# Both masked copies of a tile's first tap issued ahead of the tile's branch, in the fourth layer of a convolution chain

## The chip, the cores and the metric

One core of a Trainium2 chip runs the whole program. The metric is device time in microseconds (us), the median over the runs of a kernel. Engines: TensorE (PE), VectorE (DVE), ScalarE (ACT), GpSimd (POOL) and SyncE (SP, which here issues DMAs); DVEq is DVE's instruction sequencer.

## What is computed

Four residual layers on x of shape (8, 32, 128, 128), float32: `x = x + layer(group_norm(x))`, with each channel its own group. The change lies in the fourth, called layer 3, a modulated deformable 3x3 convolution followed by batch norm and ReLU:

```python
off_out = _conv2d(x, w_off, b_off)
o1, o2, m = jnp.split(off_out, 3, axis=1)
...
sampled = _bilinear_gather(x, py, px) * mask[:, None]
out = jnp.einsum('bckhw,ock->bohw', sampled, weight.reshape(...)) + bias
...
return jax.nn.relu(y)
```

For each of the 9 taps and each pixel, the value is read at a position moved by an offset that the layer computes itself, from four neighbouring pixels, and the nine sampled images are multiplied with the weights and added up.

## The kernel before

Layer 3 works on the 8 images as two halves (g = 0, 1) of four images by 32 channels on the 128 partitions, and each half as 16 tiles of 8 rows (1024 pixels), so there are 32 tiles with 9 taps each. As long as no offset is longer than one pixel, a tile takes the near path: the four neighbours are then the tap's centre pixel, one row or column neighbour, and the diagonal one, on the side that the offset's sign says. Otherwise it takes the far path, which sums over a window.

The near path goes, for each tap k of tile n:

- ACT (`base`, L1556) copies shifted rows of the image into slot k % 3 of the array D, two taps ahead.
- PE (`encode`, L1677, line L1680) spreads the signs of the offsets as byte codes into PSUM, also ahead.
- DVE (`pick_across`, L1477) waits for both, does a one-column copy (L1480), and with a masked copy (L1481) takes the other column neighbours where the sign in x says so. `pick_down` (L1485) drains (L1486), does a masked copy for the sign in y (L1488), and drains with the signal `picked` (L1491). Then L1521 multiplies the centre pixel with its weight, which PE (`centre`, L1667 to L1675, line L1669) has spread into PSUM.
- POOL waits for `picked` and for the maps of weights, and makes the other three products (L1389).
- SP (`fan_out`, L1318) sends the maps of weights to all channels, 12 DMAs of 128 KB for a tap, each group after the product that frees its buffer.
- PE (`mix`, L1683, line L1688) multiplies the four products with the weights, each after its own signal, then encodes tap k + 2 (after `picked` of tap k + 1), then does a piece of the offsets' convolution for a later tile (L1662).

The order on DVE is written out by hand. `tile` (L1524) is a branch on the register `far_away`, with the far path first in memory and the near path behind it. Behind both come the signal `tile_done` (L1530), for which SP's `keep` (12 small DMAs of 36 KB in each tile, L1296) waits, and `begin_tile` (L1500) for the next tile: it copies the rows of the image into XT (L1504) and runs `pick_across` for tap 0. So tap 0's first masked copy is issued ahead of the next tile's branch, and its second one behind it. The tiles of a half are tile 0, a loop of 7 turns with two tiles each (L1540), and tile 15:

```python
            def near_tile(g, t, n, first, more):
                for k in range(K):
                    if k:
                        ...
                        pick_across(k, n)
                        ...
                    pick_down(k)
                    beside(g, t, n, k, first, more)
```

A tile whose beginning is followed by the loop's branch back meets two branches in a row, that of the loop (L1540) and its own (L1526); this holds for the first tile of each turn but the first turn's.

Of the kernel before, what the change touches and what calls it, by code (L numbers as in the profile page):

```python
# [444 lines left out]
def window(nc, dve, far, farf, fari, index, h0, tap):  # L445

    top = far[0:1, :]
    nc.vector.tensor_scalar(farf[:, 0:1], top, float(H), None, ALU.min)
    dve.drain()
    nc.vector.tensor_copy(fari[:, 0:1], farf[:, 0:1])  # L450
    dve.drain()
    nc.vector.tensor_copy(farf[:, 1:2], fari[:, 0:1])
    dve.drain()
    nc.vector.tensor_tensor(farf[:, 2:3], farf[:, 1:2], farf[:, 0:1], ALU.is_lt)
    dve.drain()
    nc.vector.tensor_tensor(farf[:, 3:4], farf[:, 1:2], farf[:, 2:3], ALU.add)
    dve.drain()
    nc.vector.tensor_scalar(farf[:, 3:4], farf[:, 3:4], float(tap), float(H), ALU.add, ALU.min)
    dve.drain()
    nc.vector.tensor_tensor(fari[:, 0:1], farf[:, 3:4], index[0:1, 0, bass.ds(h0 + IDX0 + RO, 1)], ALU.min)  # L460
    nc.vector.tensor_tensor(fari[:, 2:3], farf[:, 3:4], index[0:1, 1, bass.ds(h0 + IDX0 - H, 1)], ALU.min)
    nc.vector.tensor_copy(fari[:, 1:4:2], farf[:, 3:4].to_broadcast([1, 2]))
    dve.drain()
    return [dve.value_load(fari[0:1, n:n + 1], min_val=0, max_val=H) for n in range(4)]
# [747 lines left out]
def layer3_sample(nc, arena, psum, stats, a, x3, raw):  # L1212
# [27 lines left out]
    tick, still = carve(1), carve(1)  # L1240
# [27 lines left out]
    def window_of(base, offset, dims):  # L1268

        return bass.AP(tensor=base.tensor, offset=base.offset + offset, ap=[list(base.ap[0])] + [list(d) for d in dims])  # L1270

    with ExitStack() as held:
# [134 lines left out]
        def _(dve):  # L1407
# [20 lines left out]
            def find_signs(n):  # L1428
                if n is not None:
                    dve.wait_ge(coded, n * K + K)  # L1430
                nc.vector.tensor_scalar(signs[0:MR], NEXT[0:MR, :], 0.0, None, ALU.is_gt)
                dve.drain().then_inc(signed, 1)
# [8 lines left out]
            def beside(g, t, n, k, first, more):  # L1441
                if k == 1 and not first:
                    leave(g, t - 1)
                if k == 4 and more:
                    measure(n + 1)

            def far_tile(g, t, n, h0, first, more):

                dve.wait_ge(off_in, (n + 1) * OFFS)
                dve.wait_ge(normed, (g + 1) * PARTS)  # L1450
                for k in range(K):
                    N = n * K + k
                    dve.wait_ge(based, N + 1)
                    nc.vector.tensor_copy(tick, still).then_inc(picked, 1)
                    beside(g, t, n, k, first, more)
                    if k == K - 1 and more:
                        find_signs(n)
                    dve.wait_ge(a00_in, N + 1)
                    dve.wait_ge(prod, 3 * N + 9)
                    nc.vector.tensor_copy(tick, still)  # L1460
                    reach = window(nc, dve, mine, farf, fari, index, h0, 1)
                    scratch = [Dv[:, k % 3, q, :, 0:W] for q in (P0, XYP, XP, YP)]
                    window_tap(nc, dve, reach, k, OFF, index, IMG, h0, h0 * PW + (TOP * PW + 1), scratch)
                    dve.drain().then_inc(p0_ready, 1)
                if more:
                    find_far(n + 1)
                    dve.reg_load(far_away, flag)

            def slot(k, q):

                return (k % 3 * 4 + q) * DP

            def centre_of(k):

                return 1 + (2 + k // 3 - 1) * PW + 1 + k % 3 - 1

            def pick_across(k, n):  # L1477
                dve.wait_ge(based, n * K + k + 1)
                dve.wait_ge(coded, n * K + k + 1)
                nc.vector.tensor_copy(tick, still)  # L1480
                nc.vector.copy_predicated(window_of(D, slot(k, XYP), ((DP, 3), (PW, RO), (1, W))),  # L1481
                                          sign_x.unsqueeze(1).to_broadcast([P, 3, RO, W]),
                                          window_of(XT, centre_of(k) - PW + 1, ((PW, 3), (PW, RO), (1, W))))

            def pick_down(k):  # L1485
                dve.drain()  # L1486
                to_row_below = XT.offset + centre_of(k) + PW - D.offset - slot(k, UP)
                nc.vector.copy_predicated(window_of(D, slot(k, XYP), ((3 * DP, 2), (PW, RO), (1, W))),  # L1488
                                          sign_y.unsqueeze(1).to_broadcast([P, 2, RO, W]),
                                          window_of(D, slot(k, UP), ((to_row_below, 2), (PW, RO), (1, W))))  # L1490
                dve.drain().then_inc(picked, 1)  # L1491

            def find_far(n):
                dve.wait_ge(far_ready, 16 * (n + 1))
                nc.vector.tensor_reduce(mine[0:1, :], reach_row, AX.X, ALU.max)
                dve.drain()
                nc.vector.tensor_scalar(flag, mine[0:1, :], 1.0, None, ALU.is_gt)
                dve.drain()

            def begin_tile(g, t, n):  # L1500
                dve.wait_ge(normed, (g + 1) * PARTS)
                start = nc.s_assert_within(t * (RO * PW) + ((TOP - 2) * PW - 1), 0, (H + TOP) * PW)
                dve.drain()
                nc.vector.tensor_copy(XT, IMG[:, bass.ds(start, XTN)])  # L1504
                dve.drain()
                pick_across(0, n)

            def near_tile(g, t, n, first, more):
                for k in range(K):
                    if k:  # L1510
                        if k == K - 1 and more:
                            find_far(n + 1)
                        pick_across(k, n)
                        if k == K - 1 and more:
                            dve.reg_load(far_away, flag)
                    pick_down(k)
                    beside(g, t, n, k, first, more)
                    if k == K - 1 and more:
                        find_signs(n)
                    dve.wait_ge(a00_in, n * K + k + 1)  # L1520
                    nc.vector.tensor_tensor(Dv[:, k % 3, P0, :, 0:W], window_of(XT, centre_of(k), ((PW, RO), (1, W))), A00,  # L1521
                                            ALU.mult).then_inc(p0_ready, 1)

            def tile(g, t, first=False, more=True):  # L1524
                n = g * STEPS + t
                with dve.If_ne(far_away, 0):  # L1526
                    far_tile(g, t, n, t * RO, first, more)
                with dve.Else():
                    near_tile(g, t, n, first, more)
                dve.sem_inc(tile_done, 1)  # L1530
                if more:
                    begin_tile(g, t + 1, n + 1)
            for g in range(G):
                measure(g * STEPS)
                find_signs(None)
                find_far(g * STEPS)
                dve.reg_load(far_away, flag)
                begin_tile(g, 0, g * STEPS)
                tile(g, 0, first=True)
                with dve.Fori(0, STEPS // 2 - 1) as i:  # L1540
                    for odd in range(2):
                        tile(g, i * 2 + (1 + odd))
                tile(g, STEPS - 1, more=False)
                dve.sem_inc(half_done, 1)
                leave(g, STEPS - 1)
# [391 lines left out]
```

## Time and profile before

| | |
|---|---|
| median of 3 runs | 5517.88 us (5512.16 to 5519.65) |
| profiled execution | 5525.14 us, with a span of 5523.1 us |
| mean granted clock of TensorE | 0.89 |
| busy share of the span | PE 77%, DVE 68%, POOL 56%, ACT 37% |
| layer 3's tiles in the span | about 2670 to 5366 us |

The span runs from the first to the last recorded instruction of the profiled execution. A busy time counts instructions that work; branches, waits and drains of a sequencer are not counted. In the lists of groups the number behind the bar is the busy time of all, then the mean of one in ns, then the idle time of the engine just in front of them and what ended it; "issue" is idle time that ended with nothing that the profile shows. Ends of matmuls are modelled. Windows give the busy time of each engine in a stretch, the granted clock of TensorE (1.00 is 2.4 GHz, 0.50 is 1.2 GHz) and the busy share of the 16 DMA engines.

### The profile page before, as it was taken

What the parts mean: (1) busy time and instruction counts of PE and PEld (TensorE: products, weight loads), DVE (VectorE), ACT (ScalarE), POOL (GpSimd) and SP (SyncE); (2) the same over time, 40 slices, a digit from 0 to 9 for tenths busy, and PEclk for the clock granted to TensorE, in tenths of its full rate; (3) what the DMA queues carried; (4) which work ended last, traced back from release to release, by engine and by line L of the source; (5) the groups of instructions that cost most, each with busy time, mean ns of one, the idle gap of its engine ahead of it and who ended that gap; (6) DMA issues with size and microseconds to landing.
All of it is one profiled execution on the core that took longest, in us unless ns stands there. A gap on an engine that the chain in (4) does not pass through costs nothing. (4 is left out here: it accounts for less than half of the span.)

```text
span 5523.1 us, 78027 instructions
## 1 busy us (share of the span) xinstructions
PE 4260.3 (77%) x28232; PEld 1661.1 (30%) x28232; DVE 3744.2 (68%) x3299; ACT 2063.9 (37%) x1594; POOL 3067.9 (56%) x1380
## 2 busy tenths in 40 slices
PE   2789956777767699463798888898789889999870
PEld 0233312222222488342222222232222222222220
DVE  8262448484848321684598888898759888889872
ACT  0111143444444244000454444545344445454432
POOL 1000036272726111784587877888658788888870
PEclk9899978888888899786899999999889999999985
DMA  1050331414140455565587888888778788888779
GB/s 71 1 183 1 116 66 31 93 26 99 19 105 1 123 152 148 179 216 178 134 210 194 207 204 197 201 204 202 187 173 207 191 201 204 200 204 202 195 183 354
DMA packets 336522, 836.87 MB, mean 152 GB/s; under 512 B 94856, under 2 KB 127880, under 8 KB 322824
## 3 DMA queue, kind: packets, MB, share of 16 engines
q1 hardware_dynamic: 271240, 672.59, 48.2%
q10 hardware_dynamic: 48256, 92.85, 6.1%
q0 software_dynamic: 16640, 67.12, 4.3%
q8 instruction: 140, 2.29, 0.2%
q14 instruction: 246, 2.02, 0.1%
HBM read 658.17 MB, written 131.60 MB: 143 GB/s over the span
## 5 line engine op out<-in xcount | busy, mean ns | idle before, releaser
L1389 POOL TENSOR_TENSOR arena<-arena 128x1024 f32<-128x1024 f32 x864 | 1904.5, 2231 | 510.5 <-DVEq L1491 389.1
L157 PE MATMUL psum<-arena 64*64 64x512 f32 x11520 | 1312.4, 614 | 540.6 <-ACTq L815 190.3
L1565 ACT ACTIVATE arena<-arena 128x3072 f32 (+1 forms) x288 | 798.1, 2771 | 1225.9 <-PE psum L1688 1020.8
L1688 PE MATMUL psum<-arena 64*64 64x512 f32 x9216 | 1146.6, 623 | 105.1 <-POOL arena L1389 98.0
L1481 DVE COPY_PREDICATED arena<-psum,arena 128x3072 f32<-128x3072 uint8 x288 | 1067.1, 3705 | 0.0
L157 PEld LDWEIGHTS psum<-arena 64*64 64x64 f32 x11520 | 459.1, 138 | 1393.0 <-issue 1034.8
L1488 DVE COPY_PREDICATED arena<-psum,arena 128x2048 f32<-128x2048 uint8 x288 | 723.1, 2511 | 110.9 <-issue 90.3
L1662 PE MATMUL psum<-arena 128*109 (+1 forms) x1152 | 568.7, 626 | 91.0 <-ACT arena L1637 83.8
L1669 PE MATMUL psum<-arena 36*128 36x512 f32 x1152 | 596.6, 639 | 44.3 <-POOLq L1379 22.3
L1688 PEld LDWEIGHTS psum<-arena 64*64 64x64 f32 x9216 | 323.2, 137 | 896.8 <-issue 895.6
L1521 DVE TENSOR_TENSOR arena<-arena,psum 128x1024 f32<-128x1024 f32 x288 | 351.5, 1220 | 37.3 <-PE psum L1669 4.4
L585 POOL MEMSET arena<- 128x1152 f32 x1 | 1.1, 1057 | 672.6 <-POOLq L191 672.6
L1669 PEld LDWEIGHTS psum<-arena 36*128 36x128 f32 x1152 | 199.9, 193 | 408.4 <-issue 322.9
L1135 PE MATMUL psum<-arena 64*64 64x256 f32 x3072 | 204.4, 432 | 147.1 <-issue 105.0
L1048 POOL TENSOR_TENSOR arena<-arena 128x2048 f32<-128x2048 f32 x64 | 287.4, 4529 | 41.8 <-DMA arena<-hartley 26.6
L1662 PEld LDWEIGHTS psum<-arena 128*109 128x109 f32 x1152 | 210.1, 184 | 328.8 <-issue 287.1
L1680 PE MATMUL psum<-arena 109*128 109x512 bf16 x576 | 183.1, 401 | 159.9 <-DVEq L1491 156.1
L1568 ACT ACTIVATE arena<-arena 128x1024 f32 (+1 forms) x288 | 300.5, 1044 | 0.0
L601 POOL TENSOR_TENSOR arena<-arena 128x1024 f32<-128x1024 f32 x32 | 75.8, 2369 | 366.6 <-DVEq L692 366.3
L348 ACT ACTIVATE arena<-psum,arena 128x1024 f32<-128x1024 f32 x64 | 76.9, 1208 | 540.2 <-PE psum L157 352.4
L324 DVE TENSOR_TENSOR arena<-arena 128x512 f32<-128x512 f32 x64 | 41.4, 689 | 330.6 <-ACT arena L348 330.6
L923 DVE TENSOR_SCALAR arena<-arena 128x128 f32<-128x128 f32 x256 | 68.4, 341 | 258.3 <-DMA arena<-x 249.3
(147 smaller groups left out, 4121.0 us busy)
## 6 DMA issues: line engine op xcount, KB each, us to landing
arena<-corners SPq DMA_DIRECT2D x3456, 128.0 KB, 3.8
arena<-x SPq DMA_DIRECT2D x48, 1024.0 KB, 15.8
x<-arena ACTq DMA_DIRECT2D x128, 256.0 KB, 4.2
hartley<-arena POOLq DMA_DIRECT2D x64, 512.0 KB, 4.5
arena<-hartley SPq DMA_DIRECT2D x32, 1024.0 KB, 7.8
arena<-arena ACTq DMA_DIRECT2D x192, 144.0 KB
arena<-in_x SPq DMA_DIRECT2D x8, 2048.0 KB, 9.2
arena<-in_x SPq DMA_DIRECT2D x32, 512.0 KB, 4.0
```

Of the source, the lines that this page charges most:

```text
L157: last = nc.tensor.matmul(out(i, j), weights(i, j, t), source(i, j, t // 3, t % 3), start=(t == 0), stop=(t == K - 1), tile_position=(i * ...
L1048: last = nc.gpsimd.tensor_tensor(MOD[:, s, m].rearrange("p g (h w) -> p (g h) w", w=W), SD[:, s, m // 2].rearrange("p g (h w) -> p (g h) w ...
L1135: last = nc.tensor.matmul(pv[e * HP:(e + 1) * HP, U % SLOTS, i], wrow[part, U % AHEAD, e, m, j * HP:(j + 1) * HP], src[part, :, row * W:(r ...
L1389: nc.gpsimd.tensor_tensor(d[:, q], d[:, q], tap[:, m], ALU.mult).then_inc(prod, 1)
L1481: nc.vector.copy_predicated(window_of(D, slot(k, XYP), ((DP, 3), (PW, RO), (1, W))), sign_x.unsqueeze(1).to_broadcast([P, 3, RO, W]), wind ...
L1488: nc.vector.copy_predicated(window_of(D, slot(k, XYP), ((3 * DP, 2), (PW, RO), (1, W))), sign_y.unsqueeze(1).to_broadcast([P, 2, RO, W]), ...
L1521: nc.vector.tensor_tensor(Dv[:, k % 3, P0, :, 0:W], window_of(XT, centre_of(k), ((PW, RO), (1, W))), A00, ALU.mult).then_inc(p0_ready, 1)
L1565: nc.scalar.activation(Dv[:, s, XYP:UP + 1, :, 0:W], shifted(1, ((PW, 3), (PW, RO), (1, W))), ACT.Identity)
L1568: nc.scalar.activation(Dv[:, s, YP, :, 0:W], window_of(IMG[:, bass.ds(start, (RO + 2) * PW)], 0, ((PW, RO), (1, W))), ACT.Identity).then_i ...
L1662: last = nc.tensor.matmul(out, woff[:, j], bordered[:, bass.ds(t * RO + half * (RO // 2) + j // 3, RO // 2), j % 3:j % 3 + W], start=(j == ...
L1669: return nc.tensor.matmul(out, sel[rows, k], src[rows, half * BANK:(half + 1) * BANK], start=True, stop=True)
L1688: last = nc.tensor.matmul(mixed[e * HP:(e + 1) * HP, p], wd[rows, k], Dv[rows, k % 3, q, e * (RO // 2):(e + 1) * (RO // 2), 0:W], start=st ...
```

## The change

`pick_down(0)`, that is the drain, the second masked copy and the drain with the signal, moves from the near path into `begin_tile`, right behind `pick_across(0, n)`. The near path calls `pick_down` for the taps from 1 on. Because the signal `picked` of tap 0 is now given ahead of the branch on either path, the far path leaves out its own for tap 0.

```diff
@@ far_tile
                     dve.wait_ge(based, N + 1)
-                    nc.vector.tensor_copy(tick, still).then_inc(picked, 1)
+                    if k:
+                        nc.vector.tensor_copy(tick, still).then_inc(picked, 1)
                     beside(g, t, n, k, first, more)
@@ begin_tile
                 pick_across(0, n)
+                pick_down(0)
 
@@ near_tile
                         if k == K - 1 and more:
                             dve.reg_load(far_away, flag)
-                    pick_down(k)
+                        pick_down(k)
                     beside(g, t, n, k, first, more)
```

## Rows read from the trace of the kernel before

**Rows 1.** Windows: busy us of each engine, granted clock, DMA share, GB/s.

```profile
3000.00:3500.00 500.00, 448.62 (x2306) 143.57 (x2310) 442.15 (x263) 241.40 (x146) 407.13 (x184) 0.96 0.84 200
```

**Rows 2.** Groups of DVE from 2650 to 5400 us.

```profile
L1481 DVE COPY_PREDICATED arena<-psum,arena 128x3072 f32<-128x3072 uint8 x288 | 1067.1, 3705 | 0.0
L1488 DVE COPY_PREDICATED arena<-psum,arena 128x2048 f32<-128x2048 uint8 x288 | 723.1, 2511 | 110.9 <-issue 90.3
...
L1480 DVE COPY arena<-arena 128x1 f32<-128x1 f32 x288 | 43.1, 150 | 137.6 <-PE psum L1680 129.2 <-issue 6.8
```

**Rows 3.** Timeline of DVE, a loop-back tile: start, length, line, idle time before.

```profile
3083.75 3.75 DVE L1481 COPY_PREDICATED arena<-psum,arena 128x3072 f32<-128x3072 uint8 x1
3094.31 2.46 DVE L1488 COPY_PREDICATED arena<-psum,arena 128x2048 f32<-128x2048 uint8 x1 [6.81 <-issue]
3097.00 1.22 DVE L1521 TENSOR_TENSOR arena<-arena,psum 128x1024 f32<-128x1024 f32 x1 [0.24 <-issue]
```

**Rows 4.** Sequencer records of that tile by line: durations in ns, first and last start.

```profile
L1540 DVEq COMPARE_BRANCH  x1: 63/63/63, 3083.8 to 3083.8; - x1
...
L1526 DVEq COMPARE_BRANCH  x1: 56/56/56, 3087.7 to 3087.7; - x1
...
L1486 DVEq DRAIN  x1: 269/269/269, 3094.0 to 3094.0; - x1
...
L1491 DVEq DRAIN  x1: 2460/2460/2460, 3094.3 to 3094.3; - x1
```

**Rows 5.** Timeline of DVE and sequencer records, a plain tile of the first half.

```profile
3167.92 3.72 DVE L1481 COPY_PREDICATED arena<-psum,arena 128x3072 f32<-128x3072 uint8 x1
...
3174.32 1.22 DVE L1521 TENSOR_TENSOR arena<-arena,psum 128x1024 f32<-128x1024 f32 x1
...
L1526 DVEq COMPARE_BRANCH  x1: 63/63/63, 3167.9 to 3167.9; - x1
...
L1486 DVEq DRAIN  x1: 985/985/985, 3170.7 to 3170.7; - x1
```

**Rows 6.** Windows as in rows 1: loop-back tile, plain tile, plain tile of the second half.

```profile
3087.75:3093.75 6.00, 1.26 (x12) 0.33 (x8) 0.00 (x0) 4.59 (x3) 0.00 (x0) 0.79 1.06 234
3093.75:3099.75 6.00, 2.90 (x5) 1.36 (x6) 5.20 (x4) 0.13 (x1) 2.88 (x2) 0.50 0.33 67
...
3167.92:3169.92 2.00, 2.00 (x8) 0.58 (x10) 2.00 (x2) 1.36 (x2) 2.00 (x2) 1.00 0.02 4
...
3173.92:3177.92 4.00, 3.64 (x9) 1.48 (x10) 3.87 (x4) 4.00 (x3) 3.47 (x2) 1.00 0.93 203
...
4389.38:4393.88 4.50, 4.50 (x32) 1.49 (x34) 3.74 (x2) 1.28 (x2) 3.88 (x2) 1.00 0.66 204
4395.68:4399.68 4.00, 3.11 (x8) 1.29 (x9) 3.88 (x4) 3.82 (x3) 2.94 (x2) 1.00 0.40 87
```

**Rows 7.** Timeline of DVE, second half: a plain tile and two loop-back tiles.

```profile
4311.87 2.46 DVE L1488 COPY_PREDICATED arena<-psum,arena 128x2048 f32<-128x2048 uint8 x1 [8.05 <-issue]
...
4394.01 2.47 DVE L1488 COPY_PREDICATED arena<-psum,arena 128x2048 f32<-128x2048 uint8 x1 [0.89 <-issue]
...
4971.68 2.47 DVE L1488 COPY_PREDICATED arena<-psum,arena 128x2048 f32<-128x2048 uint8 x1 [5.31 <-issue]
```

**Rows 8.** Waits of L1480 in 2842:3907 and 4221:5288 (us, times); timelines of DVE, POOL.

```profile
  PE psum L1680: 39.9, 37
...
  PE psum L1680: 45.4, 37
...
3156.94 0.15 DVE L1480 COPY arena<-arena 128x1 f32<-128x1 f32 x1 [1.00 <-PE psum L1680]
...
3690.76 2.17 POOL L1389 TENSOR_TENSOR arena<-arena 128x1024 f32<-128x1024 f32 x1 [2.71 <-DMA arena<-corners]
...
3893.85 0.15 DVE L1480 COPY arena<-arena 128x1 f32<-128x1 f32 x1 [5.21 <-PE psum L1680]
...
4328.97 0.15 DVE L1480 COPY arena<-arena 128x1 f32<-128x1 f32 x1 [4.04 <-PE psum L1680]
```

## The prediction

> **What bounds the kernel now.** I first read busy time in a stretch in the middle of layer 3 [rows 1]: VectorE (DVE) works 442 of 500 us, TensorE 449, GpSimd 407. TensorE's number includes modelled ends, so I followed DVE. Its groups over layer 3 [rows 2] show 288 pairs of masked copies, L1481 (3.71 us) and L1488 (2.51 us), one pair for each of 9 taps of 32 tiles, and two kinds of idle time: 90.3 us in front of L1488, put down to "issue", and 129.2 us in front of L1480, which waits until TensorE has written the codes of a tap (L1680). The reader is to see that 90.3 us wait for no other engine.
>
> The timeline of DVE shows where they lie: between the two copies of a tile's first tap only [rows 3]. The sequencer's records in between [rows 4] name the cause. L1481 starts at 3083.75; the loop's branch (L1540) is taken at 3083.8, and the next instruction (L1526, the tile's branch) comes at 3087.7; that is taken too, and the next (L1486's drain) comes at 3094.0. So two taken branches stall the sequencer 3.9 and 6.3 us; L1481, already issued, covers the first 3.7 us of them, and 6.8 stay visible. A tile entered without the loop's branch ("plain") has one taken branch, 2.8 us (3167.9 to 3170.7), all of it under L1481 [rows 5]. Of 32 tiles 12 are loop-back tiles, 14 plain ones, and 6 stand at the ends of the two halves (first, second and last of each).
>
> How long a stall is goes with the DMA traffic of that moment [rows 6]: 2.8 us where the 16 engines are 0.02 busy, 4.5 where 0.66 (the plain tiles of the second half: 3.74 of L1481 + 0.89 idle - 0.14 [rows 7]), 6.3 for the tile's branch of a loop-back tile where 1.06. The traffic has a pattern in each tile: in a loop-back tile 1.06 until 10 us after L1481's start, then a lull of 0.33 for 6 us [rows 6], in which SP issues the small transfers of `keep`.
>
> The Trainium skill (Runtime: NRT & Kernel Launch, Instruction fetch mechanics) says that a taken branch to a page not in the window waits until that page has come by DMA; this agrees with a stall that grows with the traffic.
>
> **The change, part by part.** *Removed:* the copy with signal of far_tile's tap 0. All 288 L1488 ran, so that path never runs here: 0. *Moved in front of the branch:* L1486's drain, L1488, and L1491's drain with the signal `picked`. No DMA is issued by these. They pass two things on DVE's queue, the loop's branch and the tile's branch; `tile_done`, for which SP waits, stands ahead of them as before.
>
> *What the branch now stands behind.* L1491's drain starts at 3094.3 and takes 2460 ns; the next instruction starts after its end, 3096.8 [rows 3, 4], so a drain holds the sequencer. With the change, both branches are reached only when both copies are done, 6.3 us after L1481's start (3.71 + 2.51 and two gaps [rows 2]). Nothing of DVE's own covers the stall any more, and what is queued behind it is L1521 of tap 0. I call X the time from the start of L1481 to that of L1521 in tap 0: X after = 6.3 + stall + 0.2.
>
> *The stalls after.* They begin 6.3 us later, so they meet other traffic. The loop's branch (+6.4 to +10) lies in full traffic as now: 3.9. The tile's branch of a loop-back tile then starts at +10, in the lull (0.33): bounds are 2.8 and 6.3; I take 3.9, between 2.8 at 0.02 and 4.5 at 0.66 with some room, as a loop-back tile fetches twice in a row. A plain tile of the first half goes the other way: its stall moves from idle engines to a share of 0.93, bounds 2.8 and 6.3, taken 3.9, nearest to the 4.5 at 0.66 but with the lull coming. A plain tile of the second half goes from 0.66 to 0.40: 3.5, bounds 2.8 and 4.5.
>
> - Loop-back, first half (6): X now 13.25 in [rows 3], 13.7 on the six; after 6.3 + 3.9 + 3.9 + 0.2 = 14.3: +0.6 each, +4.
> - Loop-back, second half (6): four have X near 11.4 (3.74 + 5.31 + 2.7 = 11.75 in [rows 7]), two 14.2 (8.05 idle); after about 14.0: +2.6 x 4, 0 x 2, together +10.
> - Plain, first half (7): X now 6.4 [rows 5], after 10.4: +3.9 x 7 = +27.
> - Plain, second half (7): now 7.2, after 10.0: +2.8 x 7 = +20.
>
> That is +61 us on DVE's own path.
>
> *What comes out of later waits.* `picked` of tap 0 now rises 6.5 us after L1481's start instead of 13.1, so in a loop-back tile TensorE does tap 1's encode and the next convolution and centre matmuls inside the stall, where it now idles, and GpSimd starts its products earlier. Today TensorE resumes only after L1491 and at a clock of 0.50 [rows 6], and DVE then waits for the codes at taps 2 and 3, up to 4.04 us. In plain tiles of the first half the wait is at tap 4 and comes from GpSimd, which waits for map transfers [rows 8]; those land at their own time, and DVE asks 3.9 us later. The stretches of 13 tiles hold 39.9 and 45.4 us of these waits [rows 8]. Not removable is about 1.0 us at tap 8 of each tile, between two short reductions, and once 5.21, where TensorE itself stalls: 17.5 and 13.5 us. The rest, 22.4 and 31.9, I take as gone: -54. The six end tiles hold the other 43.9 of the 129.2 us, more than six stalls of 4 us; I count them as 0.
>
> Sum: +61 - 54 = +7 us. The profiled execution took 5525.14 us around a span of 5523.1, 0.13% over the median of 5517.88; set on the median, 5525.
>
> A second rule would speak of a much larger gain: the Trainium skill (Advanced Engine Details and Errata, Control Flow Timing) gives about 108 ns for a compare-and-branch. By it the stall after would be 0.1 to 0.2 us, which is the last rival.
>
> **The rivals.**
> - *Slower: the stall does not shorten in the lull.* If it goes by its own two fetches rather than by traffic, loop-back tiles keep X now less 3.0, which is 10.7 (first half), 8.4 and 11.2 (second), and plain tiles have 4.5: 2.9 x 6 + 0.9 x 4 + 3.4 x 2 + 1.0 x 7 + 0.6 x 7 = +39, so 5564. For it: a plain tile's stall at 0.66 is 4.5 although its traffic is not full. Against: 2.8 wherever the engines idle. It decides from 0.35 us more in each loop-back tile than I took. 0.24.
> - *Slower: a new wait for codes.* TensorE's idle time moves behind the centre matmuls: once tap 1's centre is done it waits for L1521, which ends at about +15.5 in loop-back tiles. If its clock falls there, as it does now after the idle stretch, taps 2 and 3 are late again; at half of the 4.04, 2 x 12 = +24: 5549. Against: this idle time is shorter than today's, which runs from about 3089.0 (1.26 of work after 3087.75 [rows 6]) to 3096.8. 0.12.
> - *Faster: short stalls.* At 2.8 each, loop-back tiles win 2.2 x 12, plain ones 1.1 x 7 and 0.7 x 7: -39, 5486; since +6.4 to +10 is not idle, about two thirds, 5500. 0.20.
> - *The change does more than I think: the drain does not hold the branch.* Then both copies cover the stall: 2.5 x 12 + 0.9 x 7 = -36 from today, and -54: 5428. Against: [rows 3, 4]. 0.01.
> - *The stall is not the branch's.* If a taken branch itself costs next to nothing and the gap belongs to the copy behind it, the 90.3 us and the 54 us go: 5374. Against: in [rows 4] nothing but the branch stands between 3087.7 and 3094.0. 0.01.
>
> **How the numbers follow.** Likeliest, 0.42: cost and cover nearly cancel, 5525. A measurement of this kernel can tell about 0.2%, 11 us. Faster: 0.20 + 0.01 + 0.01 = 0.22; slower: 0.24 + 0.12 = 0.36; within: 0.42. Both signs hold most of the chance together; the likeliest case alone runs from 5508 to 5529. The range, 5495 to 5578, takes in the first two rivals with half of their waits kept and most of the third; it leaves out the far end of the third, the last two, and the case in which no later wait shrinks (+61, with long stalls +100).
>
> **What would show it.** Right: the idle time in front of L1488 gone, and in its place idle time with "issue" in front of L1521 at tap 0, near 8 us in loop-back tiles and 3.5 to 4 in plain ones, some 160 us in all; GpSimd's and TensorE's waits for L1491 shorter at tap 0, longer at tap 1; codes waits on L1480 down from 129 to about 60. Wrong: the idle time in front of L1521 over 200 us or under 115 (the stalls), codes waits still near 100 (the cover), or a gap that is visible nowhere (the drain).

## The result and the profile after

The changed kernel takes 5560.69 us (median of 4 runs, 5557.71 to 5564.63), the kernel before beside it 5515.02 (4 runs, 5501.4 to 5519.65). The ratio is 1.0087, with a 95% interval of 1.0068 to 1.0107: slower by 0.9%. The time lies in the range given, but the likeliest case, no change, did not come. The profiled execution took 5564.63 us around a span of 5562.3. Of all executions below only one is left out of its ratio, a slow one of 9862.38 us among the twelve of the kernel with drain and signal both behind the branch.

All line numbers from here on are those of the kernel named. In the changed kernel the one-column copy is L1481, the first masked copy L1482, the second one L1489, the drain with `picked` L1492, the product with the centre L1523, the tile's branch L1528 and the loop's L1542. On TensorE, encode is L1682, centre L1671, mix L1690 and the offsets' convolution L1664.

The costliest groups on the page of the changed kernel:

```profile
L1389 POOL TENSOR_TENSOR arena<-arena 128x1024 f32<-128x1024 f32 x864 | 1902.9, 2232 | 559.0 <-DVEq L1492 486.7
...
L1690 PE MATMUL psum<-arena 64*64 64x512 f32 x9216 | 1185.9, 644 | 75.7 <-POOL arena L1389 70.4
...
L1671 PE MATMUL psum<-arena 36*128 36x512 f32 x1152 | 621.4, 662 | 169.1 <-DVE arena L1523 145.6
L1489 DVE COPY_PREDICATED arena<-psum,arena 128x2048 f32<-128x2048 uint8 x288 | 724.0, 2514 | 22.4
...
L1523 DVE TENSOR_TENSOR arena<-arena,psum 128x1024 f32<-128x1024 f32 x288 | 351.6, 1221 | 198.3 <-issue 169.0
...
L1682 PE MATMUL psum<-arena 109*128 109x512 bf16 x576 | 176.9, 389 | 77.3 <-DVEq L1492 77.0
```

Beside [rows 2], the 90.3 us of "issue" in front of the second masked copy are gone, and 169.0 us of it stand in front of the product. The work itself (723.1 us then, 724.0 now for the second copy) has not changed.

The groups of TensorE and GpSimd in layer 3 of the kernel before (2650 to 5400 us), for the lines that answer to L1682, L1671, L1690 and L1389 above:

```profile
L1680 PE MATMUL psum<-arena 109*128 109x512 bf16 x576 | 183.1, 401 | 159.9 <-DVEq L1491 156.1 <-DVEq L1432 3.9
L1669 PE MATMUL psum<-arena 36*128 36x512 f32 x1152 | 596.6, 639 | 44.3 <-POOLq L1379 22.3 <-DVE arena L1521 21.1
L1688 PE MATMUL psum<-arena 64*64 64x512 f32 x9216 | 1146.6, 623 | 105.1 <-POOL arena L1389 98.0 <-issue 4.9 <-DVE arena L1521 1.6
L1389 POOL TENSOR_TENSOR arena<-arena 128x1024 f32<-128x1024 f32 x864 | 1904.5, 2231 | 510.5 <-DVEq L1491 389.1 <-DMA arena<-corners 92.4 <-issue 26.0
```

These are the rows to compare first. Encode's wait for `picked` fell from 156.1 to 77.0 us, as an earlier signal should make it. But centre's wait for the product rose from 21.1 to 145.6. TensorE's two waits together grew from 177 to 223 us, and its wait for GpSimd's products in front of mix fell from 98.0 to 70.4: its idle time was not filled, most of it moved one step down its queue. GpSimd's wait for the copies grew as well, by 98 us; its idle time as a whole grew by 49 (510.5 to 559.0), as its wait for the maps shrank.

What DVE still waits for codes stands in three answers on the one-column copy L1481: its group in layer 3, then the part of each stretch of 13 tiles (2839.2 to 3923 and 4240 to 5320 us), in us and times:

```profile
L1481 DVE COPY arena<-arena 128x1 f32<-128x1 f32 x288 | 43.1, 150 | 118.4 <-PE psum L1682 108.2 <-issue 9.5
...
  PE psum L1682: 34.4, 36
...
  PE psum L1682: 28.9, 33
```

Against 129.2, 39.9 and 45.4 [rows 2, 8] that is 21 us less in all, 22 in the two stretches.

The same two kinds of tile as in [rows 3 to 5], first the loop-back tile, with DVE's timeline and the sequencer's records:

```profile
3086.39 3.73 DVE L1482 COPY_PREDICATED arena<-psum,arena 128x3072 f32<-128x3072 uint8 x1
3090.19 2.48 DVE L1489 COPY_PREDICATED arena<-psum,arena 128x2048 f32<-128x2048 uint8 x1
3101.39 1.22 DVE L1523 TENSOR_TENSOR arena<-arena,psum 128x1024 f32<-128x1024 f32 x1 [8.72 <-issue]
```

```profile
L1492 DVEq DRAIN  x1: 2487/2487/2487, 3090.2 to 3090.2; - x1
...
L1542 DVEq COMPARE_BRANCH  x1: 62/62/62, 3092.8 to 3092.8; - x1
...
L1528 DVEq COMPARE_BRANCH  x1: 56/56/56, 3097.5 to 3097.5; - x1
```

The drain holds the sequencer until 3092.7, the loop's branch comes at 3092.8, the tile's branch 4.7 us later, and the product 3.9 us after that. Nothing covers any of it: 8.72 us idle.

The plain tile, on DVE and TensorE:

```profile
3172.25 3.73 DVE L1482 COPY_PREDICATED arena<-psum,arena 128x3072 f32<-128x3072 uint8 x1
3176.06 2.48 DVE L1489 COPY_PREDICATED arena<-psum,arena 128x2048 f32<-128x2048 uint8 x1
3183.29 1.22 DVE L1523 TENSOR_TENSOR arena<-arena,psum 128x1024 f32<-128x1024 f32 x1 [4.75 <-issue]
...
3202.40 0.15 DVE L1481 COPY arena<-arena 128x1 f32<-128x1 f32 x1 [0.91 <-PE psum L1682]
```

```profile
3178.63 0.61 PE L1682 MATMUL psum<-arena 109*128 109x512 bf16 x2 [1.11 <-DVEq L1492]
3179.07 1.88 PE L1664 MATMUL psum<-arena 128*109 x4
3184.57 3.78 PE L1671 MATMUL psum<-arena 36*128 36x512 f32 x4 [3.62 <-DVE arena L1523]
3188.28 4.86 PE L1690 MATMUL psum<-arena 64*64 64x512 f32 x32
3193.07 0.61 PE L1682 MATMUL psum<-arena 109*128 109x512 bf16 x2
3193.51 2.74 PE L1664 MATMUL psum<-arena 128*109 x6
```

Encode of tap 1 and four matmuls of the convolution run inside the stall, as the prediction said. Then TensorE stands still for 3.62 us, since centre of tap 1 waits for the product of tap 0, and that is behind the branch. When it resumes, centre takes 3.78 us where four of these matmuls take 1.98 a few us later. Windows of that tile (PE, PEld, DVE, ACT, POOL busy, granted clock, DMA share, GB/s), and two of the loop-back tile ahead of them:

```profile
3092.75:3097.50 4.75, 2.33 (x6) 0.81 (x6) 0.00 (x0) 3.77 (x3) 4.72 (x3) 1.00 0.72 148
3097.50:3101.39 3.89, 0.00 (x0) 0.00 (x0) 0.00 (x1) 0.00 (x0) 1.73 (x1) 0.64 0.28 54
...
3180.98:3184.55 3.57, 0.00 (x0) 0.00 (x0) 1.26 (x3) 1.40 (x2) 3.57 (x2) 0.91 0.47 88
3184.55:3190.75 6.20, 6.18 (x16) 1.97 (x20) 6.13 (x3) 0.00 (x0) 0.71 (x1) 0.50 0.25 58
3190.75:3196.00 5.25, 5.25 (x32) 1.73 (x24) 4.73 (x6) 2.63 (x1) 5.13 (x3) 1.00 1.01 240
```

The granted clock is 0.50 (1.2 GHz) for 6.2 us after the idle stretch. In the kernel before, the plain tile stayed at 1.00 there [rows 6]. So the plain tile has gained what, in the rows of before, only loop-back tiles had, an idle TensorE followed by half clock, and a wait for codes at tap 3 (3202.40).

The balance, worked out from DVE's timelines, from the first masked copy of the first tile to that of the last one: 2617.4 us before, 2657.4 after, +40.0. The time X from the first masked copy's start to the product at tap 0 makes +67 of it (31 tiles), the waits for codes at taps 1 to 8 make -24, all else together -3.

### The profile page after: what moved, and what is told of

It reads as the page before. It is cut to its first block and busy times, and to the rows that moved or that the text cites. A ratio compares the mean times of both kernels' runs of the same rounds, so it can differ in the third digit from the quotient of the medians.

```text
span 5562.3 us, 78027 instructions
## 1 busy us (share of the span) xinstructions
PE 4282.1 (77%) x28232; PEld 1667.6 (30%) x28232; DVE 3741.3 (67%) x3299; ACT 2063.5 (37%) x1594; POOL 3067.2 (55%) x1380
## 5 line engine op out<-in xcount | busy, mean ns | idle before, releaser
L1389 POOL TENSOR_TENSOR arena<-arena 128x1024 f32<-128x1024 f32 x864 | 1902.9, 2232 | 559.0 <-DVEq L1492 486.7
L157 PE MATMUL psum<-arena 64*64 64x512 f32 x11520 | 1302.4, 611 | 545.1 <-ACTq L815 190.3
L1690 PE MATMUL psum<-arena 64*64 64x512 f32 x9216 | 1185.9, 644 | 75.7 <-POOL arena L1389 70.4
L1482 DVE COPY_PREDICATED arena<-psum,arena 128x3072 f32<-128x3072 uint8 x288 | 1065.7, 3700 | 0.0
L1671 PE MATMUL psum<-arena 36*128 36x512 f32 x1152 | 621.4, 662 | 169.1 <-DVE arena L1523 145.6
L1489 DVE COPY_PREDICATED arena<-psum,arena 128x2048 f32<-128x2048 uint8 x288 | 724.0, 2514 | 22.4
L1664 PE MATMUL psum<-arena 128*109 (+1 forms) x1152 | 540.0, 599 | 91.6 <-ACT arena L1639 83.9
L1690 PEld LDWEIGHTS psum<-arena 64*64 64x64 f32 x9216 | 335.8, 142 | 910.6 <-issue 908.8
L1523 DVE TENSOR_TENSOR arena<-arena,psum 128x1024 f32<-128x1024 f32 x288 | 351.6, 1221 | 198.3 <-issue 169.0
L1671 PEld LDWEIGHTS psum<-arena 36*128 36x128 f32 x1152 | 204.6, 197 | 530.7 <-issue 299.6
L1664 PEld LDWEIGHTS psum<-arena 128*109 128x109 f32 x1152 | 200.4, 176 | 315.6 <-issue 273.5
L1682 PE MATMUL psum<-arena 109*128 109x512 bf16 x576 | 176.9, 389 | 77.3 <-DVEq L1492 77.0
```

The costliest lines, as they stand in the source:

```text
L157: last = nc.tensor.matmul(out(i, j), weights(i, j, t), source(i, j, t // 3, t % 3), start=(t == 0), stop=(t == K - 1), tile_position=(i * ...
L1389: nc.gpsimd.tensor_tensor(d[:, q], d[:, q], tap[:, m], ALU.mult).then_inc(prod, 1)
L1664: last = nc.tensor.matmul(out, woff[:, j], bordered[:, bass.ds(t * RO + half * (RO // 2) + j // 3, RO // 2), j % 3:j % 3 + W], start=(j == ...
L1671: return nc.tensor.matmul(out, sel[rows, k], src[rows, half * BANK:(half + 1) * BANK], start=True, stop=True)
L1690: last = nc.tensor.matmul(mixed[e * HP:(e + 1) * HP, p], wd[rows, k], Dv[rows, k % 3, q, e * (RO // 2):(e + 1) * (RO // 2), 0:W], start=st ...
```

## The experiments

Ratios are to the kernel before, run on the same chip.

**Who carries the signal.** Tap 0's second copy (`copy` in the edit) raises `picked` itself, and the drain behind it stands behind the branch, on either path. The drain between the two copies stays ahead of the branch.

```diff
-                dve.drain().then_inc(picked, 1)
+                (dve.drain() if last else copy).then_inc(picked, 1)
...
-                pick_down(0)
+                pick_down(0, False)
...
                         pick_down(k)
+                    else:
+                        dve.drain()
```

> The changed kernel, but for tap 0 the signal picked is carried by the second masked copy itself, and the drain behind it stands behind the branch. Theory (a drain ahead of the branch takes the cover away from the stall): the branches are reached when the first copy is done, about 3.9 us after its start instead of 6.4, so the time from the first copy to the product of tap 0 falls by some 2 us in each of 32 tiles (sum over the tiles from 369 to about 315 us), picked still rises at +6.3, and the time falls by about 54, from 5561 to some 5507 us. Rival (the stall grew by itself, by the new place of the code or by its traffic, and the drain does not matter): the sum stays near 369 and the time near 5561.

5514.01 us, ratio 1.0004 (0.9991 to 1.0018). Groups of DVE and TensorE in layer 3 of this kernel:

```profile
L1526 DVE TENSOR_TENSOR arena<-arena,psum 128x1024 f32<-128x1024 f32 x288 | 351.6, 1221 | 147.8 <-issue 117.8 <-PE psum L1674 4.5
L1482 DVE COPY arena<-arena 128x1 f32<-128x1 f32 x288 | 43.1, 150 | 112.7 <-PE psum L1685 104.3 <-issue 7.1
...
L1674 PE MATMUL psum<-arena 36*128 36x512 f32 x1152 | 612.2, 654 | 126.2 <-DVE arena L1526 103.5 <-POOLq L1379 22.0
```

The idle time in front of the product fell from 169.0 to 117.8 us, and with it the whole loss of the change. The drain behind the second copy is what the change costs: without it the stall begins when that copy has been issued instead of when it has ended.

**Drain and signal both behind the branch**, so that only the copy and the drain in front of it move ahead.

```diff
-                dve.drain().then_inc(picked, 1)
+                if last:
+                    dve.drain().then_inc(picked, 1)
...
                         pick_down(k)
+                    else:
+                        dve.drain().then_inc(picked, 1)
```

> The changed kernel with both copies of tap 0 ahead of the branch, but the drain and the signal picked behind it. Theory (drain): the second copy covers part of the stall as in the run with the signal on the copy, so the sum of the times from first copy to product is about 315 us again; but picked comes only behind the stall, as in the kernel before, so DVE's waits for codes stay near 130 us instead of 108: about 5530 us. What lies between this run and the one with the signal on the copy is the worth of the early signal, some 20 us. Rival (the early signal is what costs, as it lets TensorE run dry behind it): this run is the faster of the two, near 5510 or below.

5516.61 us, ratio 1.0006 (0.9987 to 1.0024): the same as with the early signal. The group of the one-column copy in layer 3:

```profile
L1482 DVE COPY arena<-arena 128x1 f32<-128x1 f32 x288 | 43.2, 150 | 125.2 <-PE psum L1686 116.3 <-issue 7.4 <-ACT arena L1574 0.4
```

Its waits for codes are 116.3 us, and X sums to 307 (signal on the copy: 104.3 and 317; before: 129.2 and 299). So an early `picked` by itself is worth nothing that these runs can tell: the 12 us that the codes gain stand against 10 us more in X. The expectation, which put this kernel well above the one with the early signal, missed.

**One drain and nothing else.** The kernel before with a drain behind `pick_across(0, n)`.

```diff
                 pick_across(0, n)
+                dve.drain()
```

> The kernel before with one drain more, and nothing moved: a drain ahead of the branch, behind tap 0's first copy; the second copy stays behind the branch. Theory (a drain ahead of the branch is what costs): the branches are reached at +3.9 us instead of +0.1, nothing covers the stall, and the second copy still follows it, so the time from first copy to product of tap 0 grows by some 3 us a tile (from 299 us in all to about 395) and the time by 60 to 80 us, to about 5580. Rival (the cost of the change comes from what TensorE does with the early signal, and a drain by itself is hidden): no change, about 5511.

5611.11 us, ratio 1.0178 (1.0150 to 1.0205). Groups from 2650 to 5400 us, which ends in the last tile, so that 280 and 281 of the 288 stand there:

```profile
L1488 DVE COPY_PREDICATED arena<-psum,arena 128x2048 f32<-128x2048 uint8 x280 | 702.0, 2507 | 195.7 <-issue 176.4
...
L1480 DVE COPY arena<-arena 128x1 f32<-128x1 f32 x281 | 42.0, 149 | 161.9 <-PE psum L1681 153.9 <-issue 6.8
...
L1681 PE MATMUL psum<-arena 109*128 109x512 bf16 x562 | 184.7, 413 | 248.7 <-DVEq L1491 248.6
```

The idle time in front of the second copy nearly doubles (90.3 to 176.4), and the waits for codes grow by 25 us. X sums to 380 us (before: 299), where 395 were expected; the waits for codes had no term in the expectation, and the time is some 30 us over it. No copy and no signal was moved in the program, so the drain alone brings the stall into view. That it also delays `picked`, and with it the codes, fits encode's wait for it (156.1 to 248.6 us).

**No branch at all.** The kernel before without the tile's branch; this leaves out the far path.

```diff
-                with dve.If_ne(far_away, 0):
-                    far_tile(g, t, n, t * RO, first, more)
-                with dve.Else():
-                    near_tile(g, t, n, first, more)
+                near_tile(g, t, n, first, more)
```

> The kernel before without the far path and without the tile's branch (the far path, which these inputs do not take, is left out). Theory (the gap in front of the second copy is the stall of the two taken branches and nothing else): the 90 us in front of the second copy vanish, with only the loop's branch left, which the first copy covers; some of it comes back as waits for codes, since TensorE is nearly as busy as DVE: 5440 to 5470 us. Rival (the gap belongs to the copy or to the signal traffic around it): idle time in front of the second copy stays at 50 us or more and the time near 5518.

5422.61 us, ratio 0.9834 (0.9814 to 0.9854), faster than expected. Groups in layer 3:

```profile
L1488 DVE COPY_PREDICATED arena<-psum,arena 128x2048 f32<-128x2048 uint8 x288 | 725.1, 2518 | 22.3
...
L1480 DVE COPY arena<-arena 128x1 f32<-128x1 f32 x288 | 43.3, 150 | 131.4 <-PE psum L1677 122.6 <-issue 6.6
...
L1685 PE MATMUL psum<-arena 64*64 64x512 f32 x9216 | 1161.1, 630 | 117.8 <-POOL arena L1389 113.4 <-issue 2.0 <-DVE arena L1521 1.2
L1666 PE MATMUL psum<-arena 36*128 36x512 f32 x1152 | 598.3, 641 | 54.8 <-DVE arena L1521 32.4 <-POOLq L1379 22.4
...
L1677 PE MATMUL psum<-arena 109*128 109x512 bf16 x576 | 178.9, 393 | 56.3 <-DVEq L1491 49.8 <-DVEq L1432 6.4
```

X is 6.4 to 6.5 us in every tile of the two stretches; the sum falls from 299 to 210. The loop's branch is still there, and stays under the first copy when it comes alone. With the branch go packets of the instruction queue q14 of the DMA engines: from 2650 to 5400 us there are 52 of them here, 165 in the kernel before and in the changed one. But the waits for codes are still 122.6 us. By tap, from the timelines, those at taps 2 and 3 fell from 44.9 to 12.4, and those at taps 4, 5 and 7 rose from 45.6 to 73.5. The prediction took them as a debt of the stall; by this run they are as much DVE being ahead of TensorE and GpSimd, and came back at another tap when DVE got faster.

**TensorE's order.** The changed kernel with the mix of GpSimd's three products in front of centre at tap 0.

```diff
-                    if nk or more:
-                        ...
-                        centre(par if nk else 1 - par, nk, N + 1)
                     if k == 0:
                         pe.wait_ge(y_ready, n + 1)
-                    pe.wait_ge(p0_ready, N + 2)
-                    mix(k, P0, k == 0, False)
-                    ...
+                        pe.wait_ge(prod, 3 * N + 7)
+                        mix(k, XP, True, False)
+                        ...
+                        centre(par, 1, N + 1)
+                        pe.wait_ge(p0_ready, N + 2)
+                        mix(k, P0, False, False).then_inc(mix_done, 1)
```

> The changed kernel with another order on TensorE for tap 0 alone: the mix of the three products of GpSimd first, then the centre matmuls of tap 1, then the mix of DVE's product. Theory (of the 54 us of codes waits that the prediction took as gone only 22 went, because TensorE's centre matmuls of tap 1 wait for DVE's product of tap 0, so that TensorE stands idle in the stall, falls to 1.2 GHz and is late with the codes of taps 2 and 3): TensorE now works in the stall, the codes waits of taps 2 and 3 (46 us) nearly vanish, the time from first copy to product stays (369 us in all), and the time falls by 30 to 45, to about 5520 us. Rival (those waits come from GpSimd's products or the map transfers, not from TensorE's order): the codes waits stay near 108 us and the time near 5561.

5556.72 us, ratio 1.0088 (1.0070 to 1.0105): no gain, where about 5520 was expected. Groups in layer 3:

```profile
L1523 DVE TENSOR_TENSOR arena<-arena,psum 128x1024 f32<-128x1024 f32 x288 | 351.5, 1221 | 209.7 <-issue 160.9 <-PE psum L1671 22.7
L1481 DVE COPY arena<-arena 128x1 f32<-128x1 f32 x288 | 43.0, 149 | 96.8 <-PE psum L1682 85.7 <-issue 10.1
```

The waits for codes fell by 22 us, but DVE's product now waits 22.7 us for centre (2.9 in the changed kernel): one wait for the other. The waits at taps 2 and 3, which were to vanish nearly, are still 34.8 us.

**TensorE kept busy.** The changed kernel with the encode of tap 1 done six times over, as filler for the stall.

```diff
-                for b in range(Q):
+                for b in list(range(Q)) * (6 if k == 1 else 1):
```

> The changed kernel with TensorE given needless work in the stall: the encode of tap 1 is done six times over (10 matmuls more in each tile, about 3 us, with the same result). Theory (behind the early signal TensorE runs dry until DVE's product of tap 0, falls to 1.2 GHz and is then late with the codes of taps 2 and 3): although there is more work, the granted clock after the stall is higher, the codes waits of taps 2 and 3 fall from 46 us to about 20, and the time falls by about 20, to 5540 us. Rival (the clock does not set these waits): the waits stay or grow, and the time is 5561 or more.

5569.45 us, ratio 1.0111 (1.0088 to 1.0135). The group in layer 3:

```profile
L1481 DVE COPY arena<-arena 128x1 f32<-128x1 f32 x288 | 43.0, 149 | 118.0 <-PE psum L1682 107.7 <-issue 9.5
```

Waits at taps 2 and 3 fell from 45.8 to 26.4 us, so idle time and half clock of TensorE do cause part of those. The waits of all taps did not fall (107.7 against 108.2): taps 1, 4 and 6 took 46.5 where they had 26.7. Removing a wait at one tap did not remove it from the tile. The time, expected at 5540, did not fall.

**The product ahead of the branch too**, so that centre can run inside the stall; this leaves out tap 0 of the far path.

```diff
                 pick_down(0)
+                centre_product(0, n)
...
-                    dve.wait_ge(a00_in, n * K + k + 1)
-                    nc.vector.tensor_tensor(...).then_inc(p0_ready, 1)
+                    if k:
+                        centre_product(k, n)
```

> The changed kernel with DVE's product of tap 0 ahead of the branch too, behind the second copy; the far path's tap 0, which does not run here, is left out. Theory: TensorE's centre matmuls of tap 1 and its first mix then run in the stall. DVE's own path is shorter by 1.2 us a tile, as the product covers that much (38 us), and the codes waits fall from 108 us to about 60, those of tap 8 and of the first tile of each half: 5475 us, faster than both kernels. Rival (TensorE is late for another reason, GpSimd's products or the maps): only the 38 us, about 5523.

5516.64 us, ratio 1.0006 (0.9991 to 1.0021). The group of the one-column copy in layer 3, and a loop-back tile on TensorE and DVE:

```profile
L1481 DVE COPY arena<-arena 128x1 f32<-128x1 f32 x288 | 43.2, 150 | 232.0 <-issue 120.3 <-PE psum L1687 89.9 <-ACT arena L1575 20.8
```

```profile
3416.30 1.98 PE L1676 MATMUL psum<-arena 36*128 36x512 f32 x4
3418.21 3.66 PE L1695 MATMUL psum<-arena 64*64 64x512 f32 x32
3429.10 1.03 PE L1687 MATMUL psum<-arena 109*128 109x512 bf16 x2 [7.23 <-DVEq L1492]
3429.93 4.66 PE L1669 MATMUL psum<-arena 128*109 x6
...
3440.73 0.15 DVE L1481 COPY arena<-arena 128x1 f32<-128x1 f32 x1 [1.19 <-PE psum L1687]
```

This is the cover that the prediction wrongly took for given: centre and mix now run in the stall, at 3416.30 and 3418.21. It wins back the loss of the change, and no more. The stall stands in front of tap 1 (120.3 us of "issue", and 20.8 put down to ACT in seven tiles, 2.5 to 3.5 us each, as long as the stalls beside them), and TensorE runs dry there instead: 7.23 us for `picked` of tap 1, then half clock (encode 1.03 us instead of 0.60, six matmuls of the convolution 4.66 instead of 2.74 in the plain tile above), and a codes wait at tap 3. Even with the cover, 89.9 us of waits stay, where the prediction's -54 would have left 75.

**The same with the far path whole**: the product has its own signal, and its mix comes last on TensorE.

```diff
+                centre_product(0, n, spread)
...
+                    if k:
+                        centre_product(k, n, p0_ready)
+                    else:
+                        dve.drain().then_inc(p0_ready, 1)
...
+                    pe.wait_ge(spread, n + 1)
```

> As the run with the product of tap 0 ahead of the branch, but so that the far path stays whole: the product tells TensorE with a signal of its own that tap 1's centre matmuls may run, DVE's signal that the product may be mixed stays behind the branch, and TensorE mixes it last in tap 0. Theory: the same gain, less a few us where the mix of the product comes behind the stall: 5475 to 5490 us. Rival: TensorE's last mix, now behind the branch, makes the codes of tap 2 late again, and the time is 5510 or more.

5539.58 us, ratio 1.0051 (1.0032 to 1.0070). The group of the one-column copy in layer 3:

```profile
L1482 DVE COPY arena<-arena 128x1 f32<-128x1 f32 x288 | 43.2, 150 | 255.6 <-issue 148.2 <-PE psum L1693 91.6 <-ACT arena L1578 14.9
```

The expectation missed. The number is on the side of its rival, but not for the rival's reason: the waits for codes stayed (91.6 against 89.9; at tap 2 6.4 against 4.7). The idle time in front of tap 1, "issue" and ACT together, grew from 141 to 163 us, nearly the 23 us over the kernel with the shortened far path. Most of that lies in the seven plain tiles of the second half, 4.6 to 5.2 us each where there were 2.2 to 2.4: the sequencer stands still there for another 2.4 to 2.5 us (4400.4 to 4402.9 in one of them) without a branch, and one packet of the instruction queue falls into each of these pauses. Where the longer code comes to lie in memory is a likely reason; that was not tried apart.

## Why the prediction was right or wrong

**The cause of the 90.3 us: right.** The drain holds the branch, and the copies no longer cover the stall. The two last rivals fell: the gap is neither invisible nor that of the copy, since it went to the product when both copies had moved, and it was gone without the tile's branch. What fills it is a fetch of instructions, as two counts show: it goes with 113 packets of the instruction queue q14 fewer in the kernel without the branch (52 instead of 165), and in the changed kernel one such packet falls between the end of the copies and the product in each of the 20 plain and end tiles, and three in each of the 12 loop-back tiles. The Trainium skill (Runtime: NRT & Kernel Launch, Instruction fetch mechanics) says that a taken branch to a target outside the window waits until that page has come by DMA; the trace after agrees, with these packets and waits of 4.7 us at a DMA share of 0.72 and 3.9 at 0.28. The 108 ns that the Trainium skill (Advanced Engine Details and Errata, Control Flow Timing) gives for a compare-and-branch do not hold for these branches: the branch's own record takes 56 to 63 ns, and the next instruction comes microseconds later.

**The +61 on DVE's path: right in size, with a term left out.** X by kind of tile, from the timelines, in us for all tiles of a kind:

| tiles | X before | X after | change | predicted |
|---|---|---|---|---|
| loop-back, first half (6) | 81.8 | 87.8 | +6 | +4 |
| loop-back, second half (6) | 73.9 | 82.5 | +9 | +10 |
| plain, first half (7) | 45.3 | 73.7 | +28 | +27 |
| plain, second half (7) | 50.2 | 66.0 | +16 | +20 |
| six end tiles | 48.1 | 59.3 | +11 | 0 |

The 26 inner tiles give +59. The rival by which the stall does not shorten in the lull fell, as did that of short stalls: X less the 6.5 us of the copies leaves 8.1 and 7.3 us in loop-back tiles of the two halves, 4.0 and 2.9 in plain ones, where 7.8, 7.5, 3.9 and 3.5 were taken. In the loop-back tile shown the tile's branch took 3.9 us in the lull, as taken, and the loop's 4.7 against 3.9. The idle time forecast in front of the product, some 160 us, came as 169.0. The step "I count them as 0" failed: the end tiles' waits were 43.9 us and are 44.9 (108.2 - 34.4 - 28.9). They are longer than the stalls and still absorbed none of them; why was not tried.

**The -54: wrong, and this is most of the miss.** "The rest, 22.4 and 31.9, I take as gone": measured 5.5 and 16.5, together 22. The sign that the prediction named for it came: codes waits of 108.2 us, "still near 100". The failed step under it is that TensorE does "tap 1's encode and the next convolution and centre matmuls inside the stall". Encode and convolution did; centre waits for the product of tap 0, which the change leaves behind the branch. That wait was in the code (`p0_ready`) and in the groups of before (21.1 us for L1521). I named L1521 as what is queued behind the branch on DVE, but counted on tap 1's centre as if it did not wait for it; a rival alone had TensorE wait for it, one step too late. Part of the term did come: the waits at tap 4 that go back to GpSimd's maps fell from 16.0 to 3.4 us outside tiles 0 and 16. Those at taps 2 and 3 did not: 44.9 and 45.8.

With the measured terms, 70 in place of 61 and -22 in place of -54, the sum is +48; the medians differ by 45.7, the two profiled executions, from which the terms come, by 39.5.

**The rivals.** Nearest was "a new wait for codes", given 0.12: TensorE's idle time moves, its clock falls, taps 2 and 3 are late again. It put the idle time behind the centre matmuls; the trace shows it in front of them, and in plain tiles too, where the rival had none. The first rival's 5564 lies nearer still to the measured 5560.69, but by luck: its stalls did not come. That the range holds the result is in part luck as well: it was drawn round these two rivals, not round the step that failed.

**A second weakness** lies deeper than the order on TensorE. Even where a cover was given (the product ahead) or the stall was gone (no branch), 90 and 123 us of waits stayed. The waits for codes do not follow TensorE's idle time. By the groups of encode, centre and mix over layer 3, its idle time is 309 us before and 322 after, with 129 and 108 us of codes waits; without the branch it is 229, with 123. To subtract them as a block was wrong.

## What to carry to other kernels

In these kernels an ordering drain ahead of a taken branch uncovered the branch's stall; with the drain behind the branch, and the signal there or on the last instruction, the loss was gone (1.0006 and 1.0004). Before a wait is counted as gone, go down the waiting engine's queue to the next instruction and ask what that waits for, and whether it too stands behind the thing that stalls. And a wait between two engines that are almost equally busy need not be a debt that one edit cancels: moved at one tap, it came back here at another.

## What the runs showed of the hardware

A single explicit drain in 32 places cost 95 us, nearly 3 us each (5611.11 against 5515.86). In its trace the time from first copy to product rose by 81 us, the branch's stall that no longer overlaps with the copy, and the waits for codes by 25. The pauses at the branches came with packets of the instruction queue, one in a plain tile and three in a loop-back tile; in one kernel 2.5 us of the same kind stood where there is no branch. After an idle stretch of 3.57 us TensorE's granted clock was 0.50 for 6.2 us, so that four matmuls took 3.78 us instead of 1.98; what an idle stretch costs here includes what follows it.
